# Attention, router and mixture of experts: attention order of two matmul groups, and where the output-stage and shared-FFN weights are loaded and split

**Trace summary.** The page is one execution under the profiler, slowest core; times in us unless marked ns, Lnnn a source line. Parts: engine busy times, 40 slices in busy tenths (PEclk is TensorE's granted clock), DMA queues, the critical chain, the costliest instruction groups (busy, mean ns, idle before and its releaser), DMA issues. The chain is left out here.

```text
span 1302.1 us, 23565 instructions
## 1 busy us (share of the span) xinstructions
PE 1170.8 (90%) x8906; PEld 971.9 (75%) x8906; DVE 859.4 (66%) x2182; ACT 597.7 (46%) x959; POOL 642.7 (49%) x794
## 2 busy tenths in 40 slices
PE   0997799999999448999986899999999999999997
PEld 0885566666666337988875688888888888888886
DVE  7895577777777056647886866666767666666641
ACT  1340466666656424443221545444555554554442
POOL 8000355555555445522000476677666666676754
PEclk9997799999999867899998899999999999999999
DMA  2589476786764366310031444344444444344311
GB/s 91 199 285 146 122 118 110 112 128 115 119 112 86 106 206 178 98 53 20 30 130 41 158 126 129 94 118 127 124 130 123 117 109 123 105 129 118 96 30 17
DMA packets 62349, 149.08 MB, mean 114 GB/s; under 512 B 14992, under 2 KB 31776, under 8 KB 52896
## 3 DMA queue, kind: packets, MB, share of 16 engines
q1 hardware_dynamic: 49584, 128.72, 38.3%
q0 software_dynamic: 12656, 18.90, 8.1%
HBM read 104.73 MB, written 42.34 MB: 113 GB/s over the span
## 5 line engine op out<-in xcount | busy, mean ns | idle before, releaser
L572 DVE CUSTOM_DVE_ANT_0 junk_s<-ps_s,mask 128x258 bf16<-128x258 f32 (+2 forms) x512 | 213.9, 470 | 86.5 <-PE ps_s L649 83.2
L1806 POOL TENSOR_TENSOR h_lo<-h,h_hi 128x512 fp32r<-128x512 f32 x128 | 179.0, 1410 | 117.8 <-ACT h_hi L1842 117.5
L626 ACT ACTIVATE pt<-ps_p 128x516 f32<-128x516 f32 (+2 forms) x256 | 167.3, 680 | 112.9 <-PE ps_p L673 62.1
L1916 PE MATMUL ps_gu<-xt_hi,w_hi 128*128 128x512 f32 x512 | 202.9, 396 | 2.1 <-DVE xt_lo L1865 2.1
L479 POOL TENSOR_SCALAR_AFFINE_SELECT pt<-pt 128x256 f32<-128x256 f32 x352 | 133.8, 416 | 140.3 <-ACT pt L626 140.2
L1916 PE MATMUL ps_gu<-xt_lo,w_hi 128*128 128x512 f32 x512 | 200.1, 391 | 0.0
L1916 PE MATMUL ps_gu<-xt_hi,w_lo 128*128 128x512 f32 x512 | 199.9, 390 | 0.0
L1881 DVE TENSOR_TENSOR h<-ge,ps_gu 128x512 f32<-128x512 f32 x128 | 87.8, 686 | 168.5 <-ACT ge L1836 152.1
L1743 DVE TENSOR_TENSOR w_lo<-w,w_hi 128x768 fp32r<-128x768 f32 x128 | 174.0, 1364 | 31.3 <-ACT w_hi L1738 27.8
L1815 POOL DMA_INDIRECT out<-ys,idx x64 | 139.7, 2182 | 71.7 <-ACT ys L1852 57.7
L649 PE MATMUL ps_s<-ks,qs 96*128 96x258 f32 (+2 forms) x512 | 148.7, 348 | 12.0 <-PEq L191 9.0
(11 more groups left out here) (221 smaller groups left out, 2429.7 us busy)
## 6 DMA issues: line engine op xcount, KB each, us to landing
w<-in_We SPq DMA_DIRECT2D x48, 1024.0 KB, 4.9
qk_parts<-qk SPq DMA_DIRECT2D x8, 2064.0 KB, 7.8
qs<-qk_parts SPq DMA_DIRECT2D x96, 129.0 KB, 3.8
ks<-qk_parts SPq DMA_DIRECT2D x96, 129.0 KB, 5.6
x<-in_x SPq DMA_DIRECT2D x16, 512.0 KB, 8.1
attn_t<-on SPq DMA_DIRECT2D x32, 256.0 KB, 5.7
ot<-attn_t SPq DMA_DIRECT2D x16, 256.0 KB, 5.0
rd<-rden SPq DMA_DIRECT2D x16, 256.0 KB, 4.1
```

Source lines behind the costliest of these rows:

```text
L572: dve.tensor_tensor_reduce(junk[:, (u * SG + g) % RING, 0:n], ps_s[:, (u * SG + g) % RING, 0:n], m, 1.0, -3e38, ALU.add, ALU.max, mx[:, u ...
L626: act.activation(dst, src, ACT.Exp, scale=SCALE).then_inc(exp_s, 1)
L1806: pool.tensor_tensor(h_lo[:, m], h32[:, (e * KI + m) % HB], h_hi[:, m].bitcast(F32), ALU.subtract).then_inc(hlo_s, 1)
L1916: last = pe.matmul(ps_gu[:, m % 2, n], l, r, start=c == 0, stop=c == 3 * KD - 1)
```

**Timings so far.**

| | before |
|---|---|
| time, median of 3 runs | 1303.22 us (1300.46 to 1308.63) |
| profiled execution, its own time | 1303.8 us |
| profiled execution, span | 1302.1 us |
| mean granted TensorE clock | 0.952 |
| TensorE matmul busy | 1170.8 us (90%) |
| VectorE busy | 859.4 us (66%) |
| ScalarE busy | 597.7 us (46%) |
| GpSimd busy | 642.7 us (49%) |
| attention's last value products end | 443.4 us |
| middle stage's first matmul begins | 462.8 us |
| `rd<-rden` issues, median from issue to landing | 4.1 us |

**Task.**

```python
h = layernorm(x)
Q, K, V = heads(h @ Wq + bq), heads(h @ Wk + bk), heads(h @ Wv + bv)   # 16 heads of 16
s = Q @ K.T * 16**-0.5 + mask      # |i - j| <= 64, or i == 0, or j == 0; else -inf
x = x + softmax(s) @ V @ Wo + bo
h = layernorm(x)                                     # 4096 tokens of 256
p = softmax(h @ gate_w.T).T                          # 16 experts
weight, index = top_k(p, 512)                        # each expert takes 512 tokens
for e in range(16):
    g = h[index[e]]
    out[index[e]] += (gelu(g @ Wg[e].T) * (g @ Wu[e].T)) @ Wd[e].T * weight[e]
out += gelu(h @ Sg.T) * (h @ Su.T) @ Sd.T            # the shared FFN, inner width 512
x = x + out
```

**Modification.** In attention, the value products of unit u-1 come after the transposed scores of places 1 and 5 instead of between those of 0 and 1, and of 4 and 5; the scores of unit u+2 stand at their own place each. ScalarE empties the value sums after its place 7 instead of 6.

Two tiles, `held` and `stage`, now live through the whole kernel. `held` is the projections' output tile at first; once that is stored, attention loads Wo and gate (544 columns) and the shared FFN weights (four pieces of 768 columns) through `stage`, in units 6, 9, 12, 15 and 18. In the unit after, ScalarE copies the high part after its place 3, and GpSimd subtracts at the end of its unit. The middle stage loads and splits no weights of its own; the low parts of `ot` of the first two batch rows move from GpSimd to VectorE, and the two small tables `blk` and `before` are loaded after the second bias. In the experts, `held` and `stage` serve as buffers of the same sizes as before.

```diff
# attend
+        PIECES = [(OW_AT, OW_AT + OWC, OWC)] + [(PIECE * c, SWC + PIECE * c, PIECE) for c in range(4)]
+        PIECE_AT = {6 + 3 * c: c for c in range(len(PIECES))}
+        LANDED = [16 * (c + 2) for c in range(len(PIECES))]
...
                     near_only(u, 3)
+                    if u - 1 in PIECE_AT:
+                        c = PIECE_AT[u - 1]
+                        hi, lo, n = PIECES[c]
+                        pool.wait_ge(piece_hi, c + 1)
+                        pool.tensor_tensor(held[:, lo:lo + n], staged(c), held[:, hi:hi + n].bitcast(F32),
+                                           ALU.subtract).then_inc(piece_lo, 1)
...
+                def load_piece(c):
+                    if c == 0:
+                        for h in range(2):
+                            sp.wait_ge(qk_out[h], 16 * (B // 2))
+                        sp.dma_start(staged(0)[:, 0:KD * D].rearrange("p (k n) -> p k n", k=KD), d["Wo"]).then_inc(piece_in, 16)
+                        sp.dma_start(staged(0)[:, KD * D:OWC].rearrange("p (k n) -> p k n", k=KD), d["gate"]).then_inc(piece_in, 16)
+                        sp.dma_start(stage[:, 0:D], d["bo"]).then_inc(bo_in, 16)
+                    else:
+                        sp.wait_ge(piece_lo, c)
+                        sp.dma_start(staged(c), d["Sw"][:, PIECE * (c - 1):PIECE * c]).then_inc(piece_in, 16)
...
                         act.activation(dst, src, ACT.Exp, scale=SCALE).then_inc(exp_s, 1)
-                        if n == 6 and u >= 1:
+                        if n == 7 and u >= 1:
                             out_rows(u - 1)
                         if n == 5 and u + 1 < NU:
                             far_rows(u + 1)
+                        if n == 3 and u - 1 in PIECE_AT:
+                            c = PIECE_AT[u - 1]
+                            act.wait_ge(piece_in, LANDED[c])
+                            act.activation(held[:, PIECES[c][0]:PIECES[c][0] + PIECES[c][2]], staged(c), ACT.Copy).then_inc(piece_hi, 1)
...
                 for u in range(NU):
                     for n in range(SJ):
-                        if n not in (1, 5):
-                            scores(u + 2, n)
+                        if u + 2 < NU:
+                            score(u + 2, 2 * n)
+                            score(u + 2, 2 * n + 1)
                         exponents(u, n)
-                        if n in (0, 4):
-                            scores(u + 2, n + 1)
-                            if u >= 1:
-                                times_v(u - 1, n // 2)
-                                times_v(u - 1, n // 2 + 1)
+                        if u >= 1 and n in (1, 5):
+                            times_v(u - 1, n // 2)
+                            times_v(u - 1, n // 2 + 1)
# front, GpSimd
-                for dst, src in ((wo32, "Wo"), (ga32, "gate"), (bo[:], "bo")):
-                    pool.dma_start(dst, d[src]).then_inc(w_in, 16)
-                for dst, src in ((sw32, "Sw"), (blk[:], "blk"), (before[:], "before")):
-                    pool.dma_start(dst, d[src]).then_inc(sw_in, 16)
-                pool.wait_ge(w_in, 48)
-                parts(0)
                 biased(0)
-                parts(1)
                 biased(1)
-                pool.wait_ge(swhi, 1)
-                pool.tensor_tensor(sw_lo[:], sw32, sw_hi[:].bitcast(F32), ALU.subtract).then_inc(swlo, 1)
+                for dst, src in ((blk[:], "blk"), (before[:], "before")):
+                    pool.dma_start(dst, d[src]).then_inc(sums_in, 16)
                 parts(2)
# front, ScalarE
-                act.wait_ge(w_in, 48)
-                act.activation(wo_hi[:], wo32, ACT.Copy).then_inc(whi, 1)
-                act.activation(ga_hi[:], ga32, ACT.Copy).then_inc(whi, 1)
                 ot_part(0)
                 ot_part(1)
-                act.wait_ge(sw_in, 48)
-                act.activation(sw_hi[:], sw32, ACT.Copy).then_inc(swhi, 1)
                 std_of(0)
# front, VectorE
+                def ot_low(b):
+                    dve.wait_ge(othi_s, b + 1)
+                    if b >= 1:
+                        dve.wait_ge(wo_s, b * 2)
+                    dve.tensor_tensor(ot_lo[:], ot[:, b % 2], ot_hi[:].bitcast(F32), ALU.subtract).then_inc(otlo_s, 1)
...
                 divide(0)
-                dve.wait_ge(whi, 2)
-                dve.tensor_tensor(wo_lo[:], wo32, wo_hi[:].bitcast(F32), ALU.subtract).then_inc(wlo, 1)
-                dve.tensor_tensor(ga_lo[:], ga32, ga_hi[:].bitcast(F32), ALU.subtract).then_inc(wlo, 1)
+                ot_low(0)
                 divide(1)
+                ot_low(1)
                 dve.wait_ge(den_in, 16)
```

More of the change, by code:

```diff
@@ L63 @@
 SIDE = ZC + 1
+SWC = 2 * KD * IS + KS_ * D
+OWC = KD * (D + E)
+OW_AT = 2 * SWC
+REST_AT = OW_AT + 2 * OWC
+PIECE = SWC // 4
 FAR = [0, WIN + SIDE, WIN, WIN]
@@ L104, in build @@
                  nc.sync.engine: sem("tally_sp")}
+        held = ctx.enter_context(nc.sbuf_tensor("held", [P, 2 * 4 * KD * NT * ZC], F32R))
+        stage = ctx.enter_context(nc.sbuf_tensor("stage", [P, D + PIECE], F32))
         att = ctx.enter_context(ExitStack())
@@ L113, in build, with mlp @@
         qk_in = [sem(f"a_qk_in{s}") for s in range(SL)]
-        qk = att.enter_context(nc.sbuf_tensor("qk", [P, 2, 4, KD, NT, ZC], F32R))
+        qk = held[:].rearrange("p (s c m t i) -> p s c m t i", s=2, c=4, m=KD, t=NT)
         qk_out = [sem("p_out0"), sem("p_out1")]
         project(nc, d, sem, tally, ident, bias, eps, ks, qs, v, mask, ident16, qk_in, qk, qk_out)
-        attend(nc, d, sem, tally, ks, qs, v, mask, ident16, qk_in, qk_out)
+        attend(nc, d, sem, tally, ks, qs, v, mask, ident16, qk_in, qk_out, held, stage)
         att.close()
-        mlp(nc, d, sem, tally, ident, eps)
-def mlp(nc, d, sem, tally, ident, eps):
+        mlp(nc, d, sem, tally, ident, eps, held, stage)
+def mlp(nc, d, sem, tally, ident, eps, held, stage):
     TT = T // P
@@ L140, in mlp @@
         weights = ExpertWeights(nc, ctx, sem)
-        front(nc, d, sem, tally, ident, eps, group, wparts, pm, probs, seg, cur, blk, before, lists, weights, ht_b)
+        front(nc, d, sem, tally, ident, eps, group, wparts, pm, probs, seg, cur, blk, before, lists, weights, ht_b, held, stage)
         weights.place_parts(nc, ctx)
-        experts(nc, d, sem, tally, ident, lists, weights)
+        experts(nc, d, sem, tally, ident, lists, weights, held, stage)
 def project(nc, d, sem, tally, ident, bias, eps, ks, qs, vs, mask, ident16, qk_in, qk, out_s):
@@ L410, in load_step, with attend @@
             sp.dma_start(dst[n * DH:(n + 1) * DH, u % SL].bitcast(F32), d["qk"][u // UB, part, u % UB]).then_inc(qk_in[u % SL], 16)
-def attend(nc, d, sem, tally, ks, qs, vs, mask, ident16, qk_in, qk_out):
+def attend(nc, d, sem, tally, ks, qs, vs, mask, ident16, qk_in, qk_out, held, stage):
     with ExitStack() as ctx:
@@ L448, in attend @@
         rden_out = sem("a_rden_out")
+        piece_in = sem("a_piece_in")
+        piece_hi = sem("a_piece_hi")
+        piece_lo = sem("a_piece_lo")
+        bo_in = sem("a_bo_in")
         SCORES = [(j, h) for j in range(NT) for h in range(HQ)]
@@ L456, in attend, with staged @@
         LOADS, MROWS = 6, MK
+        PIECES = [(OW_AT, OW_AT + OWC, OWC)] + [(PIECE * c, SWC + PIECE * c, PIECE) for c in range(4)]
+        PIECE_AT = {6 + 3 * c: c for c in range(len(PIECES))}
+        LANDED = [16 * (c + 2) for c in range(len(PIECES))]
+        def staged(c):
+            return stage[:, D:D + PIECES[c][2]]
         def whole(tile):
@@ L553, in _ @@
                         store(u - 2)
+                    if u in PIECE_AT:
+                        load_piece(PIECE_AT[u])
                     if b >= 1 and t == 2:
@@ L559, in _ @@
                 store(NU - 1)
+                sp.wait_ge(bo_in, 16)
                 for h in range(2):
@@ L649, in score @@
                     pe.matmul(out, q, k, start=True, stop=True).then_inc(sc_s, 1)
[L651 to L655, removed]
                 def exponents(u, n):
@@ L722, in _, with front @@
                     for n in range(SJ):
-                        if n not in (1, 5):
-                            scores(u + 2, n)
+                        if u + 2 < NU:
+                            score(u + 2, 2 * n)
+                            score(u + 2, 2 * n + 1)
                         exponents(u, n)
-                        if n in (0, 4):
-                            scores(u + 2, n + 1)
-                            if u >= 1:
-                                times_v(u - 1, n // 2)
-                                times_v(u - 1, n // 2 + 1)
+                        if u >= 1 and n in (1, 5):
+                            times_v(u - 1, n // 2)
+                            times_v(u - 1, n // 2 + 1)
                 for i in range(NT):
                     times_v(NU - 1, i)
-def front(nc, d, sem, tally, ident, eps, group, wparts, pm, probs, seg_probs, cur, blk, before, lists, weights, ht_b):
-    SWC = 2 * KD * IS + KS_ * D
```

(41 more changed lines are left out.)

**Outcome.** The kernel now needs 1.2% less time.

| | before | after |
|---|---|---|
| time, median | 1302.83 us (1300.46 to 1308.63, 4 runs) | 1287.48 us (1284.96 to 1291.63, 4 runs) |
| ratio to before | | 0.9879, 95% interval 0.9835 to 0.9922 |
| profiled execution, its own time | 1303.8 us | 1291.63 us |
| span of its profile | 1302.1 us | 1289.6 us |

The change is 1.2% faster; the interval reaches from 0.8 to 1.7%.

What follows compares the result with a forecast made beforehand. TensorE idles 19.4 us at the middle stage's start behind loads and splits, and limits attention at 98% busy. An earlier first matmul (5.7 us) and hn (6.4), less 0.6, give 11.5; less 0 to 1 for pieces: 1292 us, range 1285 to 1299.

Steps and rivals of the forecast that it cites:

- The reciprocals `rd` land sooner: Start of the middle stage: without weight loads beside it, rd lands at about 453 us instead of 457.9.
- The first low part takes 1.2 us: Start of the middle stage: 1.2 us on VectorE instead of 2.3 on GpSimd; first matmul 5.7 us earlier, with rd's gain.
- The first hn saves 6.4 us: Middle stage: hn, 7.8 us beside GpSimd's subtraction of the shared FFN weights, saves 6.4 us without that overlap.
- The second low part gives 0.6 us back: Middle stage: the second low part, now ahead of the residual on VectorE, loses about 0.6 us of the gain.
- the new order as neutral: Attention: the new order of value products and scores wins or loses nothing, since TensorE waits little there.
- the pieces: Attention: five ScalarE copies (0.8 us each) and five GpSimd subtractions (about 2 us) go into idle time, costing 0 to 1 us.

**Why the prediction was right.**

Forecast were 1292 us, range 1285 to 1299, a gain of 11 us; measured were 1287.5 us, a ratio of 0.9879 and a gain of 15.4 us. The main cause is the one that was named: the middle stage no longer loads and splits its own weights. From attention's end to the shared FFN's first gate matmul TensorE needs 32.4 us instead of 43.6, 11.2 us less; 11.5 were forecast. Of these 11.2, 3.9 lie before the first output matmul, 6.4 in the first `hn` (the last step of the second layernorm), 0.2 between the two and 0.7 between `hn` and the gate matmul. With the weights moved as in the change but attention's old order, the kernel took 1294.96 us against 1306.69 before. Not every step was right.

- **The reciprocals `rd` land sooner, since no weight loads run beside them.** Forecast were 5.1 us from their issue to the product that waits for them, 4.9 less than before; measured were 10.0 us before and 5.6 after. With the old loads put back into the new kernel it was 10.2 us. The step holds, 4.4 us in size.
- **The first low part takes 1.2 us on VectorE instead of 2.3 on GpSimd.** Wrong: 2.98 us in after, up to 3.3 in other kernels, because GpSimd's bias addition, which no longer comes behind the wait for weights and the low part itself, starts just before it. With the old loads put back the bias came later, and the low part took 1.23 us. About 1.8 us of the gain were lost here.
- **The first hn saves 6.4 us.** 7.76 us before, 1.38 after. With a subtraction of the same size put back beside it, 7.84 us, and 39.9 instead of 32.4 us to the first gate matmul. By the Trainium skill, page "SBUF — State Buffer", section "Who interferes with whom", VectorE in a mode that uses two ports, which `tensor_scalar` can enter, and GpSimd share a port pair that is locked for a whole instruction, and the second to come "fully blocks". The trace agrees with the blocking: one hn instruction lasted 6.88 us beside a subtraction of 6.68, against a median of 0.41; it does not show in which mode hn ran. By the same section a VectorE instruction with two inputs in SBUF contends with a GpSimd instruction that reads SBUF. The trace agrees: such is the low part of the point before, 2.98 against 1.23 us.
- **The second low part gives 0.6 us back.** Not seen: from the first output matmul to hn it was 11.9 us before and 11.7 after.
- **"I count the new order as neutral: TensorE waits little there, so little can be won."** This is the step that failed. The new order, put alone into the old kernel, shortened a unit (one of attention's 32 repetitions) from 9.46 to 9.30 us and attention by 5.3 us, and the kernel took 1298.35 us against 1306.69 (ratio 0.9942, 0.9906 to 0.9978). The forecast looked at TensorE's 98% busy share and took the rest for small, but 0.16 us in each of some 30 units is 5 us. Where in the unit the order saves it was not settled.
- **The weights' five loads and splits in attention (the pieces) cost 0 to 1 us.** Too low by far in the profiled execution: the two units about the third piece took 6.9 us too long. The piece was issued 4.6 us before it was wanted instead of 7.8, since the SyncE queue stood behind the store of the reciprocals, and it was used 9.45 us after its issue, where the median landing is 6.6; ScalarE waited 4.85 us, TensorE 4.1, and the granted clock was then at half for about 7 us. In four other kernels that load pieces in the same units the loss was between 0.8 and 7.2 us. It was 7.2 with the old loads put back: the piece took 9.7 us to its use, TensorE waited 4.4 and the clock fell to half. It was 0.8 with the subtraction put back: the piece took 7.2 us, TensorE waited 0.8 and the clock stayed at full. So the late issue is one part of the loss; the long landing and the halved clock are the other, and why the landing differs so from one execution to the next stays open. With the pieces in units 5, 9, 13, 17 and 21 one trace shows no stall at all.

So two errors of opposite sign stood in attention: 5.3 us won by the order and up to 7 lost by a late landing. In the profiled execution attention became 2.7 us longer, in place of the forecast 0 to 1: 5.3 less by the order, 6.9 more by the stall, and 1.0 more in the last unit, which took 10.6 us from its copy of the values to the end instead of the 9.6 of the kernel with the order alone, as the granted clock fell to half at about 444 us. That the forecast time came so near is in part luck. The median execution of after is 4 us faster than the profiled one; a shorter stall there would explain it, but only profiled executions show it, so this is argued, not shown.

From the first gate matmul to the last expert group the profile of after is 3.7 us shorter. This is not the change's doing as far as the runs tell: the kernel with the new order alone, whose middle stage and experts are those of before, needed 789.0 us there, against 794.3 before and 790.6 after. The seven traces other than that of before lie between 788.5 and 792.9 us, so single executions differ by that much.

**What to carry to other kernels.**

Before an instruction is moved off a slow chain, look at what the other engine will do at that very time: the trace showed one stretched hn and one freed GpSimd, and the freed GpSimd then stretched the next thing on the chain. A load put into a full stage needs its issue time checked in every unit where it stands, not in the typical one; here the unit behind the queue's own wait was the one that failed, by 0.8 to 7.2 us. And where a stage repeats 30 times, measure the length of a repetition in the trace, since a busy share of 98% hides 5 us.

**What the hardware showed unexpectedly.**

- After a standstill of TensorE of 4.1 us in the midst of attention the granted clock was at 0.50 instead of 1.00 (1.2 instead of 2.4 GHz) for about 7 us. With the pieces copied one unit later the standstill was 1.7 us, and the clock was at half for about 10 us. The length of a pause alone does not settle it: at the start of the last unit's value products TensorE waited 1.3 us in the kernel after and as long in the kernel with the order alone; the clock then fell to 0.50 in the first and stayed at 1.00 in the second.
- The small rows of maxima (16 KB), issued just behind a 384 KB piece in the kernel with the pieces copied one unit later, while the DMA share was about 1, landed 3 us after they were wanted, although nothing waited for the piece itself.
- Where GpSimd's bias began 0.11 us before VectorE's low part (with the old order, and with pieces in other units), that took 3.31 us: the rest of GpSimd's 2.34 us and its own undisturbed 1.23 make 3.46 in sum.
